# An LSTM solved by 13 parallel sweeps on Trainium2: fp16 parts of the input product, an integer h, and the output gate of the 16-bit sweeps as an instruction of its own

## What was changed

- x·Wx is no longer computed in fp32: x and Wx are split into a high and a low fp16 part. The high parts are multiplied ahead of sweep 0; low times high, high times low and low times low are added to z during sweeps 1, 2, 3, 4, 7 and 8. Wx is loaded as two contiguous halves, and half of Wx and of Wh on ScalarE's queue.
- The H of the 16-bit sweeps is an int16 (o·tanh·1024, in the last of them times 8), so that delta, also in sweep 0, is a difference of integers and exact. S is dropped.
- The low products take their inputs from sweeps 4 and 9 and stand ahead of the wait for delta; they run in sweeps 5, 6, 10 and 11. At the end TensorE sums all that was sent since sweep 4.
- In the 16-bit sweeps ScalarE computes G, then I and F in one instruction, and O by itself behind the tanh of the unit in front.
- x is added to the output on VectorE (yT) ahead of the transposition, and the squares that the flag uses are partly matmuls on TensorE (pe_squares), partly ScalarE instructions, three of them behind the first output copies.
- GpSimd sets up h0 in other parts; declarations, semaphores and the correcting sweep follow suit and are left out below.

```diff
-TRACKED = 9
...
-SHIFT = 12
+SHIFT = 10
 UP = 2.0 ** SHIFT
 DOWN = 2.0 ** -SHIFT
+H_UP = UP
+FINE = 8.0
+FP16_MOST = 60000.0
+PART_UP = 2.0 ** (SHIFT // 2)
+X_SQUARES = 1.0e6
...
+REST = {1: (1, 0, (G, O)), 2: (1, 0, (I, F)), 3: (0, 1, (G, O)), 4: (0, 1, (I, F)), 7: (1, 1, (G, O)), 8: (1, 1, (I, F))}
...
-LOW_FIRST = [4, 5]
+LOW_FIRST = [5, 6]
+LOW_TO = 9
...
-    H_16 = sb("H_16", [P, CHEAP, C, LEN], F16)
+    H_int = sb("H_int", [P, CHEAP, C, LEN], I16)
     H = sb("H", [P, 2, C, LEN])
-    delta_16 = sb("delta_16", [P, CHEAP, C, LEN], F16)
...
+    delta = sb("delta", [P, SWEEPS - 2, C, LEN], F16)
+    delta_last = sb("delta_last", [P, C, LEN], BF16)
+    low_H = sb("low_H", [P, C, LEN], F16)
+    low_change = sb("low_change", [P, C, LEN], F16)
...
+    def gates_by(m):
+        return 2 * m + min(m, CHEAP)
...
     def sent(m, c, t):
-        if m == 0:
...
+        return delta_last[:, c, t] if m == SWEEPS - 2 else delta[:, m, c, t]
...
-    def pe_low(b, k, m, target):
...
+    def pe_rest_of_x(pe, b, m):
+        if m in REST:
+            wx_part, x_part, gs = REST[m]
+            for target in range(C):
+                pe.wait_ge(main.gate_done[b][target], gates_by(m + 1))
+                for g in gs:
+                    for k in range(KD):
+                        nc.tensor.matmul(z_of(b, target, g), gate_w(wx_parts[wx_part], k, g, target),
+                                         x_parts[x_part][b][:, k, :], start=False, stop=True, skip_group_check=True)
+    def pe_low(pe, b, m):
+        for k in range(C):
+            for sweeps, made, moved in ((LOW_FIRST, low_H_made, low_H), (LOW_SECOND, low_change_made, low_change)):
+                if m == sweeps[k]:
+                    pe.wait_ge(made[b][k], 1)
+                    for target in range(C):
+                        pe.wait_ge(main.gate_done[b][target], gates_by(m + 1))
+                        pe_products(b, target, wh_low, k, moved[:, k, before(b)], None)
...
     def pe_window(pe, m, b):
-        w = wh_half if m >= BY_TANH + 1 else wh_high
+        w = wh_half if m == SWEEPS - 2 else wh_round
         if b == 0 and m == LOW_FIRST[0]:
             pe.wait_ge(wh_low_made, C)
-        if b == 0 and m == BY_TANH + 1:
+        if b == 0 and m == SWEEPS - 2:
             pe.wait_ge(wh_half_made, 1)
+        if m == min(REST):
+            pe.wait_ge(wx_low_made, KD)
+        if m == 3:
+            pe.wait_ge(x_low_made, BLOCKS)
+        pe_rest_of_x(pe, b, m)
+        pe_low(pe, b, m)
         for k in range(C):
-            if m == 0:
...
+            if m == 0 and b == 0:
+                pe.wait_ge(wh_round_made[k], 1)
+            pe.wait_ge(main.delta_made[b][k], m + 1)
             for target in range(C):
-                if k == 0 and target == 1:
-                    pe.wait_ge(main.gate_done[b][target], 2 * (m + 1))
                 if k == 0:
-                    for j in range(C):
-                        pe_low(b, j, m, target)
+                    pe.wait_ge(main.gate_done[b][target], gates_by(m + 1))
                 pe_products(b, target, w, k, sent(m, k, before(b)), main.z_ready[b][target] if k == C - 1 else None)
     def pe_sum_sent(pe, c):
         pe.wait_ge(idents_16_made, 2)
-        pe.wait_ge(main.gate_done[0][c], 2 * SWEEPS)
...
+        pe.wait_ge(main.gate_done[0][c], gates_by(SWEEPS))
+        nc.tensor.matmul(SUM_BANK[c], up_16[:, :], low_H[:, c, 2:LEN], start=True, stop=False, skip_group_check=True)
+        for m in range(LOW_FROM + 1, SWEEPS - 1):
+            mm = nc.tensor.matmul(SUM_BANK[c], (up_16 if m == SWEEPS - 2 else one_16)[:, :],
+                                  sent(m, c, slice(2, LEN)), start=False, stop=m == SWEEPS - 2,
                                   skip_group_check=True)
-        mm.then_inc(S_summed, 1)
-    def pe_y(pe, s, sweeps, b):
-        pe.wait_ge(s.gate_done[0][b], 2 * sweeps)
+        mm.then_inc(sent_summed, 1)
+    def pe_squares(pe):
+        pe.wait_ge(main.gate_done[1][0], gates_by(SWEEPS))
+        late = [[sent(m, c, slice(2 + r * P, 2 + (r + 1) * P)) for c in range(C) for r in range(ROWS)]
+                for m in (SWEEPS - 3, SWEEPS - 2)]
+        wx_blocks = [wx_parts[0][:, k, n * P:(n + 1) * P] for k in range(KD) for n in range(GATES * C)]
+        for n, blocks in enumerate(late + [wx_blocks]):
+            for i, each in enumerate(blocks):
+                mm = nc.tensor.matmul(SQUARES_BANK[:, n * P:(n + 1) * P], each, each, start=n == 0 and i == 0,
+                                      stop=i == len(blocks) - 1, skip_group_check=True)
+        mm.then_inc(squared, 1)
+    def pe_y(pe, s, sweeps, b, c):
+        pe.wait_ge(s.gate_done[0][b], gates_by(sweeps) if s is main else 2 * sweeps)
+        pe.wait_ge(s.yT_made[b][c], 1)
         for r in range(ROWS_B):
-            nc.tensor.matmul(Y_BANK[b][:, r * HID:(r + 1) * HID], ident[:, :], x_rows[:, b * ROWS_B + r, :],
...
+            at = (b * ROWS_B + r) * P
+            mm = nc.tensor.matmul(Y_BANK[b][:, r * HID + c * P:r * HID + (c + 1) * P], yT[c][:, at:at + P],
+                                  half_ident[:, :], start=True, stop=True, skip_group_check=True)
         mm.then_inc(s.y_summed, 1)
...
+    def act_x_high(act, b):
+        act.wait_ge(xT_made, b + 1)
+        nc.scalar.activation(x_parts[0][b][:, :, :].rearrange("p k t -> p (k t)"), XT_BANK[b],
+                             ACT.Copy, scale=PART_UP).then_inc(x_high_made, 1)
     def act_xT(act, b):
-        act.wait_ge(xT_made, b + 1)
         nc.scalar.activation(xT[b][:, :, :].rearrange("p k t -> p (k t)"), XT_BANK[b],
                              ACT.Copy, scale=UP).then_inc(xT_copied, 1)
...
+        elif cheap:
+            nc.scalar.activation(gate_of(tiles, b, c, I, 2), z_of(b, c, I, 2), ACT.Sigmoid,
+                                 scale=DOWN).then_inc(s.gate_done[b][c], 1)
         else:
             nc.scalar.activation(gate_of(tiles, b, c, I, 3), z_of(b, c, I, 3), ACT.Sigmoid,
                                  scale=DOWN).then_inc(s.gate_done[b][c], 1)
+    def act_out_gate(act, b, c):
+        nc.scalar.activation(gate_of(gates_16, b, c, O), z_of(b, c, O), ACT.Sigmoid,
+                             scale=DOWN).then_inc(main.gate_done[b][c], 1)
...
-    def act_wh_squares(act):
...
+    def act_squares(act, n, of):
+        nc.scalar.activation(square_of[n][:, :], of, ACT.Square,
+                             accum_out=squares[:, 3 + n:4 + n]).then_inc(inputs_squared, 1)
+    def act_wh_squares(act, n):
+        k, half = divmod(n, 2)
+        act.wait_ge(wh_in[k], 16)
+        act_squares(act, BLOCKS + n, wh[:, k, half * 2 * HID:(half + 1) * 2 * HID])
+    def act_x_squares(act, b):
+        act.wait_ge(xT_copied, b + 1)
+        act_squares(act, b, xT[b][:, :, :].rearrange("p k t -> p (k t)"))
     def act_y(act, s, b):
-        act.wait_ge(s.y_summed, b + 1)
+        act.wait_ge(s.y_summed, C * (b + 1))
         for r in range(ROWS_B):
             nc.scalar.activation(y_rows[:, b * ROWS_B + r, :], Y_BANK[b][:, r * HID:(r + 1) * HID],
                                  ACT.Copy).then_inc(s.y_made, 1)
...
     def dve_product(dve, s, m, b, c, cheap, by_tanh):
-        dve.wait_ge(s.gate_done[b][c], 2 * m + 2)
+        dve.wait_ge(s.gate_done[b][c], gates_by(m) + 2 if s is main else 2)
...
     def dve_H(dve, s, m, b, c, cheap, by_tanh):
         dve.wait_ge(s.tanh_done[b][c], m + 1)
+        if cheap:
+            dve.wait_ge(s.gate_done[b][c], gates_by(m + 1))
         if by_tanh:
             nc.vector.scalar_tensor_tensor(out=H_of(m if s is main else SWEEPS - 1, c, own(b)),
                                            in0=gate_of(gates, b, c, O), scalar=1.0, in1=tanh_cell[c][:, span(b)],
                                            op0=ALU.add, op1=ALU.mult).then_inc(s.H_made[b][c], 1)
         elif cheap:
-            nc.vector.tensor_tensor(out=H_16[:, m, c, own(b)], in0=gate_of(gates_16, b, c, O),
-                                    in1=tanh_16[c][:, span(b)], op=ALU.mult).then_inc(s.H_made[b][c], 1)
+            nc.vector.scalar_tensor_tensor(out=H_int[:, m, c, own(b)], in0=gate_of(gates_16, b, c, O),
+                                           scalar=H_UP * (FINE if m == CHEAP - 1 else 1.0), in1=tanh_16[c][:, span(b)],
+                                           op0=ALU.mult, op1=ALU.mult).then_inc(s.H_made[b][c], 1)
         else:
-            nc.vector.tensor_tensor(out=H_of(m, c, own(b)), in0=gate_of(gates, b, c, O),
-                                    in1=tanh_cell[c][:, span(b)], op=ALU.mult).then_inc(s.H_made[b][c], 1)
+            nc.vector.scalar_tensor_tensor(out=H_of(m, c, own(b)), in0=gate_of(gates, b, c, O), scalar=H_UP,
+                                           in1=tanh_cell[c][:, span(b)], op0=ALU.mult,
+                                           op1=ALU.mult).then_inc(s.H_made[b][c], 1)
     def dve_delta(dve, m, b, c):
         done = main.delta_made[b][c]
+        t = own(b)
         dve.wait_ge(main.H_made[b][c], m + 1)
```

(237 more changed lines are left out.)

174 lines of the change are left out of this document (39 added, 135 removed).

## The computation

```python
def lstm_forward(x, h0, Wx, Wh, b):
    Hd = h0.shape[1]
    xW = jnp.einsum('ntd,dg->ntg', x, Wx) + b
    c0 = jnp.zeros_like(h0)
    def step(carry, xw_t):
        prev_h, prev_c = carry
        a = xw_t + prev_h @ Wh
        i = jax.nn.sigmoid(a[:, :Hd])
        f = jax.nn.sigmoid(a[:, Hd:2 * Hd])
        o = jax.nn.sigmoid(a[:, 2 * Hd:3 * Hd])
        g = jnp.tanh(a[:, 3 * Hd:])
        next_c = f * prev_c + i * g
        next_h = o * jnp.tanh(next_c)
        return ((next_h, next_c), next_h)
    (_, _), hs = jax.lax.scan(step, (h0, c0), jnp.swapaxes(xW, 0, 1))
    return jnp.swapaxes(hs, 0, 1)
# x (8, 512, 256), h0 (8, 256), Wx and Wh (256, 1024), b (1024,), fp32
out = x + lstm_forward(x, h0, Wx, Wh, b)
```

## The kernel as it stood

| | |
|---|---|
| Time, median of 3 runs | 126.85 us (126.45 to 126.94) |
| Time of the profiled execution | 126.15 us |
| Its span, slowest core | 124.3 us (cores 123.6 to 124.3) |
| Granted TensorE clock, mean, by core | 0.932 to 0.952 |
| VectorE busy | 98.0 us (79%), 262 instructions |
| ScalarE busy | 88.1 us (71%), 192 instructions |
| TensorE matmuls busy | 86.5 us (70%), 560 instructions |
| GpSimd busy | 4.9 us (4%) |
| Chain that ended last | VectorE 43%, TensorE 23%, ScalarE 12%, issue 11%, DMA 5% |

### Its profile

How to read it: one execution, slowest core, us unless ns; L and a number is a source line. 1 busy time by engine, 2 the same in 40 slices (tenths; PEclk the granted TensorE clock), 3 DMA queues, 4 the chain that set the end, 5 groups by cost and what they waited for, 6 DMA issues and landing times.

```text
span 124.3 us, 1756 instructions; the slowest of 8 cores (123.6 to 124.3 us)
## 1 busy us (share of the span) xinstructions
PE 86.5 (70%) x560; PEld 61.7 (50%) x560; DVE 98.0 (79%) x262; ACT 88.1 (71%) x192; POOL 4.9 (4%) x24
## 2 busy tenths in 40 slices
PE   5659999976666666888875649657755887996400
PEld 2347868854443444666652425334343676674300
DVE  0610333668999999999999999999999999969920
ACT  4360357887888888888876778766879998967710
POOL 7100430000000000000000000000000000000000
PEclk9999999999999999999999995996899999999965
DMA  3689100000000000000000000000000000000220
GB/s 86 170 243 297 50 0 0 5 0 0 3 0 3 0 0 0 5 0 0 0 0 0 3 5 0 0 0 0 0 0 0 0 0 0 8 3 0 84 84 5
DMA packets 3804, 3.28 MB, mean 26 GB/s; under 512 B 457, under 2 KB 3537, under 8 KB 3794
## 3 DMA queue, kind: packets, MB, share of 16 engines
q1 hardware_dynamic: 3778, 3.15, 8.5%
q10 hardware_dynamic: 16, 0.00, 0.0%
HBM read 2.63 MB, written 0.52 MB: 25 GB/s over the span
## 4 chain that ended last, share of the span: by engine, by line
DVE 43%; PE 23%; ACT 12%; issue 11%; DMA 5%; SPq 1%; DVEq 0%
DVE cell L407 16%; PE Z L743 14%; PE Z L254 7%; DVE product L395 5%; DVE H L420 5%; DMA wx<-Wx 5%; DVE S L451 4%; ACT gates L343 4%; DVE delta L434 3%; DVE H L417 3%; DVE delta L429 3%; ACT gates L337 3%; ACT gates L340 2%; ACT tanh_cell L353 2%; ACT forget L348 1%
## 5 line engine op out<-in xcount | busy, mean ns | idle before, releaser
L254 PE MATMUL Z<-delta,wh_round 128*128 128x256 f16 (+1 forms) x320 | 44.9, 286 | 19.3 <-DVE delta L434 11.8
L254 PEld LDWEIGHTS Z<-delta,wh_round 128*128 128x128 f16 x320 | 29.8, 101 | 32.4 <-DVE delta L434 17.1
L343 ACT ACTIVATE gates<-Z 128x768 f16<-128x768 f32 (+1 forms) x40 | 32.4, 809 | 2.8 <-PE Z L743 2.7
L337 ACT ACTIVATE gates<-Z 128x256 f32<-128x256 f32 (+1 forms) x52 | 19.7, 380 | 6.0 <-PE Z L254 5.8
L395 DVE TENSOR_TENSOR product<-gates 128x256 f16<-128x256 f16 (+1 forms) x40 | 13.6, 340 | 7.3 <-ACT gates L343 5.7
L743 PE MATMUL Z<-xT,wx 128*128 128x256 f32 x64 | 17.2, 432 | 2.5 <-DMA wx<-Wx 2.5
L353 ACT ACTIVATE tanh_cell<-cell 128x256 f32<-128x256 f32 x28 | 11.7, 417 | 8.0 <-DVE cell L407 7.4
L743 PEld LDWEIGHTS Z<-xT,wx 128*128 128x128 f32 x64 | 13.8, 221 | 5.6 <-issue 3.3
L407 DVE TENSOR_TENSOR_SCAN cell<-gates,cell,product 128x256 f32<-128x256 f16 (+1 forms) x20 | 14.9, 745 | 0.0
L407 DVE TENSOR_TENSOR_SCAN cell<-gates,product 128x256 f32<-128x256 f16 (+1 forms) x20 | 13.7, 684 | 0.0
L353 ACT ACTIVATE tanh<-cell 128x256 f16<-128x256 f32 x24 | 10.0, 416 | 3.2 <-DVE cell L407 3.2
(11 more groups left out here) (70 smaller groups left out, 92.0 us busy)
## 6 DMA issues: line engine op xcount, KB each, us to landing
wx<-Wx SPq DMA_DIRECT2D x4, 256.0 KB, 5.8
wh<-Wh SPq DMA_DIRECT2D x2, 512.0 KB, 6.8
x_rows<-x SPq DMA_DIRECT2D x2, 256.0 KB, 4.7
out<-y_rows SPq DMA_DIRECT2D x1, 256.0 KB, 2.6
out<-y_rows SPq DMA_DIRECT2D x2, 128.0 KB, 2.2
b_rows<-b ACTq DMA_DIRECT2D x1, 4.0 KB
h0T<-h SPq DMA_DIRECT2D x1, 1.0 KB, 7.2
b_flat<-b SPq DMA_DIRECT2D x1, 4.0 KB
```

Source lines behind the costliest of these rows:

```text
L254: mm = nc.tensor.matmul(z_of(b, target, g), gate_w(w, k, g, target), moved, start=False, stop=True, skip_group_check=True)
L337: nc.scalar.activation(gate_of(tiles, b, c, G), z_of(b, c, G), ACT.Tanh, scale=DOWN).then_inc(s.gate_done[b][c], 1)
L343: nc.scalar.activation(gate_of(tiles, b, c, I, 3), z_of(b, c, I, 3), ACT.Sigmoid, scale=DOWN).then_inc(s.gate_done[b][c], 1)
```

## Measured

Run time went down by 3.6%.

| | before | after |
|---|---|---|
| Time, median of 6 runs | 126.89 us (126.45 to 127.26) | 122.53 us (121.41 to 124.01) |
| Span of the profiled execution, slowest core | 124.3 us | 119.6 us |
| VectorE / ScalarE / TensorE matmuls busy | 98.0 / 88.1 / 86.5 us | 99.6 / 88.8 / 87.1 us |

The ratio is 0.9635, 95% interval 0.9578 to 0.9691: 4.4 us faster. No engine does less in sum; the work has moved into time in which VectorE used to idle.

A forecast was written before the change was run, and what follows sets the result against it. VectorE was taken to bound the middle, input and fp32 x·Wx matmuls the start. Terms of -7 + 4.5 - 5 - 2.5 + 2.5 summed to -7.5 us, giving 119.0 us, 8 in 10 between 115.8 and 122.8.

The forecast's parts named there:

- VectorE bounds the middle: Middle of the kernel: VectorE is the limit, busy 7.82 and 8.00 us in the 8 us stretches shown.
- The start saves 7 us, first gates at about 13.5 us: Start: fp16 matmuls replace 64 fp32 ones, first gates about 13.5 us, sweep 0 at VectorE's pace; saving about 7 us.
- 16-bit sweeps: S counts nothing against a longer H, and the preparations cost 4.5 us: 16-bit sweeps: dropping S (419 ns) offsets H rising from 286 to about 420 ns; VectorE's added preparations cost about 4.5 us.
- Splitting off the output gate costs ScalarE about 0.2 us a unit, and it has room: ScalarE's gates: the split costs one instruction's start, about 0.2 us a unit, which ScalarE has room for.
- fp32 sweeps: 5 us: fp32 sweeps 6 to 8: dropping S from a full VectorE, 12 x 0.4 us, and wh_half moved ahead save about 5 us.
- Low products ahead of the last change: 2.5 us: Sweeps 11 and 12: low products no longer stand behind the last change; saving about 2.5 us.
- The end costs 2.5 us: End: ScalarE squares before the last copies, VectorE's added work and a wait for 32 squaring matmuls cost about 2.5 us.
- a sum of -7.5 us: Whole kernel: the terms -7 + 4.5 - 5 - 2.5 + 2.5 give -7.5 us, near 119 us.
- The way in which the kernel could have become slower: Whole kernel: delta loses its short form (5.7 us), rounded Wx 2 us late, end 2 us longer: 128.5 us; slower chance 0.04.

## Afterwards

### Why the prediction was right in its direction and near the upper edge of its range

**The main cause** of the gain is that the running sum S, 32 VectorE operations of about 420 ns in sweeps 1 to 8, is gone. With S alone put back the changed kernel took 129.83 us instead of 122.51, 7.3 us more, which is more than the whole gain of 4.4 us. The second is the input product in fp16 parts: with fp32 again the kernel took 125.64 us, 3.1 us more, and the flag that ends the work came 6.8 us later. What these two give is spent in part on preparing the parts of Wx, x and Wh on VectorE, on a longer H in the 16-bit sweeps, and on a longer end.

Point by point:

- *VectorE bounds the middle.* Right. It stayed 7.9 to 8.0 us busy in stretches of 8 us, and the three fp32 sweeps with S went from 23.4 to 19.9 us.
- *The start saves 7 us, first gates at about 13.5 us.* This step failed. To the first scan of sweep 1 the change saved 3.6 us (29.42 to 25.80). Part of the missing 3.4 us is only booked elsewhere: the rounding of Wh and half of the low part of Wx take 2.3 us of VectorE inside sweep 0, and the prediction had them under the 16-bit sweeps. The first gates came at 14.40 us, 0.9 us late, and the gates of the last unit of sweep 0 at 20.62 us. Three things held them. First, the second half of Wx landed at 12.37 us, 10.6 us after its request, since the load of Wh was under way at the same time; requested later, Wh let it land at 9.71 us. Second, that alone was worth little (121.24 us, no clear difference), because VectorE then waited 3.34 us for TensorE to clear the last unit's z and ScalarE was not free before 14.04 us. Third, the fp16 matmuls there started 0.213 us apart, as far as recorded fp32 matmuls once that stage was under way (16 in 3.46 us), while the prediction had set no pace for them. The count was wrong too: the 64 recorded fp32 matmuls were 32 of the program, and 32 fp16 ones replaced them.
- *Why those matmuls were slow.* The paces say that TensorE still ran at the lower of its two levels, 1.2 GHz. The 1.00 that the profile prints for this stage rests on no record: the trace's first clock row, 1.00, begins at 19.64 us, and at 19.67 us the step from matmul to matmul goes from 0.213 to 0.110 us. When the changed kernel was run once more, the row began at 17.30 us and the step halved between 17.2 and 17.4; in the kernel before, the row begins at 13.10 us and the fp32 records go from 0.427 to 0.216 us apart between 12.9 and 13.2. Eight fp16 matmuls at a recorded 0.50 later in the same execution took 1.89 us, as the first eight at the start (1.87 us):

```profile
12.90 1.87 PE L868 MATMUL Z<-x_high,wx_high 128*128 128x256 f16 x8 [2.81 <-DVE wx_high L509]
89.42 1.89 PE L278 MATMUL Z<-delta,wh_round 128*128 128x256 f16 x8 [0.38 <-DVE delta L503]
```

  TensorE began the products of x at 7.64 us before the change and at 12.90 us after it, and reached the higher level 6.5 us later too. I estimate from the two steps that this cost the 24 matmuls of the chain about 2.5 us.
- *16-bit sweeps: S counts nothing against a longer H, and the preparations cost 4.5 us.* The cost came out at 2.7 us in sweeps 1 to 5, with part of the preparation in sweep 0. "Nothing" for S against H was wrong: S put back cost 4.6 us in those sweeps on cores at full clock, 0.24 us for each of 19 operations, since only 0.7 us of idle time was left to take it, while H rose by 0.137 us in each of 20 units, 2.7 us by the means. H rose to 423 ns as forecast, and the int16 operands did not cost the difference its short form (268 ns against 267). Start and 16-bit sweeps together were forecast at -2.5 us and gave -1.0.
- *Splitting off the output gate costs ScalarE about 0.2 us a unit, and it has room.* Right: with the three gates in one instruction again the kernel took 122.31 us against 122.51, and the traces put the split at a gain of about 0.8 us. The 16-bit sweeps turn round scan, tanh and H, and the tanh had waited for the scan, not for the gates.
- *fp32 sweeps: 5 us.* Right in kind, a little large: sweeps 6 to 9 gave 4.1 us, and S was worth 0.30 us in each of its 12 places in sweeps 6 to 8, not 0.4, as neighbouring VectorE instructions overlap (a mean of 420 ns, a step of about 340 ns to the next).
- *Low products ahead of the last change: 2.5 us.* The last three sweeps gave 3.1 us. This is read from the two traces alone, and the shorter comparison work on VectorE in sweep 12 is in the same stretch; no run separates them.
- *The end costs 2.5 us.* Right in kind, too small: 3.4 us. From the last scan to the flag it went from 3.9 to 7.4 us; 1.7 us of that are the squaring matmuls and the maximum that waits for them (5.7 us without them). From the flag to the end it took 5.0 us both before and after.

So a sum of -7.5 us met -4.7 us in the traces: 3.4 us of gain missing at the start and 0.9 us each in the fp32 sweeps and at the end, against 1.8 us less cost in the 16-bit sweeps and 0.6 us more gain in the last ones. That the total still lay in the range owes something to luck: the misses at the start and in the 16-bit sweeps had opposite signs.

The way in which the kernel could have become slower, int16 operands without the short form, the rounded Wx 2 us late and an end 2 us longer than counted, did not come about: the operands kept their form, the first gates came 0.9 us later than counted, and the end cost 0.9 us more.
